# First-layer expert weights loaded per slot from HBM into four buffers, in place of a resident copy

## What was changed

The first-layer weights are no longer loaded at the start, and DVE no longer copies them. SP reads the slot's expert number and loads that expert's 640 KB from HBM into one of four slot buffers; the load for slot s waits until the first product of slot s-4 is done. PE waits for that load. The lines on DVE that find `slot_expert` move ahead of those that write the gather and scatter indices, so that they run while PE forms the token numbers. The wait for resident weights now counts the 12 loads of the second layer only.

```diff
--- before.py
+++ after.py
@@ -70,10 +70,9 @@
             return stack.enter_context(nc.semaphore(name))
 
 
-        w1_sb = sb("w1_sb", [P, E, KT, HID])
         w2_sb = sb("w2_sb", [P, E, HT, D])
 
-        slot_w1 = sb("slot_w1", [P, 2, KT * HID])
+        slot_w1 = sb("slot_w1", [P, AHEAD, KT * HID])
         b1_rows = sb("b1_rows", [E * HT, P])
         b1T = sb("b1T", [P, E * HT])
         b2_bc = sb("b2_bc", [P, E * D])
@@ -272,7 +271,7 @@
         gathered = [sem("gathered_%d" % n) for n in range(AHEAD)]
         rows_turned = sem("rows_turned")
         rows_copied = sem("rows_copied")
-        w1_ready = sem("w1_ready")
+        w1_loaded = [sem("w1_%d_loaded" % n) for n in range(AHEAD)]
         hidden_done = sem("hidden_done")
         y_biased = sem("y_biased")
         hidden_relu = sem("hidden_relu")
@@ -319,7 +318,6 @@
                          b2.rearrange("e d -> (e d)").rearrange("(a n) -> a n", a=1).to_broadcast([P, E * D])
                          ).then_inc(small_loaded, 16)
             for e in range(E):
-                sp.dma_start(w1_sb[:, e], w1[e].rearrange("(k p) i -> p k i", p=P)).then_inc(weights_loaded, 16)
                 sp.dma_start(w2_sb[:, e], w2[e].rearrange("(c p) d -> p c d", p=P)).then_inc(weights_loaded, 16)
 
             sp.wait_ge(zeros_ready, 1)
@@ -332,6 +330,25 @@
                 else:
                     sp.wait_ge(last_z_done, r - (TILES - HALVES) + 1)
                 sp.dma_start(normed_rows[r * P:(r + 1) * P, :], z_sb[:, r, :]).then_inc(z_stored, 16)
+
+            w1_rows = w1.rearrange("e (k p) i -> p e k i", p=P)
+
+            def load_w1(s, buf):
+
+                if not isinstance(s, int) or s >= AHEAD:
+                    sp.wait_ge(hidden_done, s - AHEAD + 1)
+                e = sp.value_load(slot_expert[0:1, bass.ds(s, 1)], min_val=0, max_val=E - 1)
+                sp.dma_start(slot_w1[:, buf, :].rearrange("p (a k i) -> p a k i", a=1, k=KT),
+                             w1_rows[:, bass.ds(e, 1), :, :]).then_inc(w1_loaded[buf], 16)
+
+            sp.wait_ge(experts_known, 1)
+            for s in range(AHEAD):
+                load_w1(s, s)
+            with sp.Fori(1, SLOTS // AHEAD) as i:
+                for j in range(AHEAD):
+                    load_w1(i * AHEAD + j, j)
+            for s in range(SLOTS // AHEAD * AHEAD, SLOTS):
+                load_w1(s, s % AHEAD)
 
             sp.wait_ge(sum_landed, 16 * SLOTS)
             for b in range(B):
@@ -561,17 +578,17 @@
                     last = nc.tensor.transpose(zT_ps[:, k, :], rows_sb[:, buf, k * P:(k + 1) * P], ident[:])
                 last.then_inc(rows_turned, 1)
 
-            def first_product(s, odd):
+            def first_product(s, odd, buf, nth):
 
                 pe.wait_ge(rows_copied, s + 1)
-                pe.wait_ge(w1_ready, s + 1)
+                pe.wait_ge(w1_loaded[buf], nth * 16 + 16)
 
                 if not isinstance(s, int) or s >= 2:
                     pe.wait_ge(hidden_relu, s - 1)
                 for c in range(HT):
                     for k in range(KT):
                         last = nc.tensor.matmul(
-                            hT_ps[odd][:, c, :], slot_w1[:, odd, k * HID + c * P:k * HID + (c + 1) * P],
+                            hT_ps[odd][:, c, :], slot_w1[:, buf, k * HID + c * P:k * HID + (c + 1) * P],
                             zT_sb[:, k, :], start=(k == 0), stop=(k == KT - 1))
                 last.then_inc(hidden_done, 1)
 
@@ -592,26 +609,27 @@
 
             keep_warm(6, 8)
             pe.wait_ge(experts_known, 1)
-            pe.wait_ge(weights_loaded, 32 * E)
+            pe.wait_ge(weights_loaded, 16 * E)
             turn_rows(0, 0, 0)
             keep_warm(6, 1)
-            first_product(0, 0)
+            first_product(0, 0, 0, 0)
             turn_rows(1, 1, 0)
 
             pe.wait_ge(chosen_done, 2)
             nc.tensor.matmul(mix_ps, ones_f[:], row_weight[:], start=True, stop=True).then_inc(counts_done, 1)
 
-            def step(s, odd, buf, nth):
-
-                first_product(s, odd)
-                turn_rows(s + 1, buf, nth)
+            def step(s, odd, buf, nth, next_buf, next_nth):
+
+                first_product(s, odd, buf, nth)
+                turn_rows(s + 1, next_buf, next_nth)
                 second_product(s - 1, 1 - odd, expert_of(s - 1))
 
-            step(1, 1, 2 % AHEAD, 2 // AHEAD)
+            step(1, 1, 1, 0, 2, 0)
             with pe.Fori(0, (SLOTS - 3) // AHEAD) as i:
                 for j in range(AHEAD):
-                    step(i * AHEAD + 2 + j, j % 2, (3 + j) % AHEAD, i + (3 + j) // AHEAD)
-            first_product(SLOTS - 1, 0)
+                    step(i * AHEAD + 2 + j, j % 2, (2 + j) % AHEAD, i + (2 + j) // AHEAD,
+                         (3 + j) % AHEAD, i + (3 + j) // AHEAD)
+            first_product(SLOTS - 1, 0, (SLOTS - 1) % AHEAD, (SLOTS - 1) // AHEAD)
             second_product(SLOTS - 2, 1, expert_of(SLOTS - 2))
             second_product(SLOTS - 1, 0, expert_of(SLOTS - 1))
 
@@ -1014,13 +1032,6 @@
                 token_1[:].rearrange("p (a k) r -> p a (k r)", a=1).to_broadcast(pair_slots)).then_inc(places_done, 1)
 
             landed(nc.vector.tensor_add(end_slot[:], first_slot[:], slots_of[:]))
-
-            dve.wait_ge(tokens_done, 1)
-            nc.vector.tensor_scalar(gather_idx[:], token_ps, -1.0, 0.0, ALU.add, ALU.max).then_inc(indices_done, 1)
-            landed(nc.vector.tensor_scalar(empty[:], token_ps, 0.0, spare_1[:], ALU.is_equal, ALU.mult))
-            nc.vector.scalar_tensor_tensor(out=scatter_idx[:], in0=token_ps, scalar=-1.0, in1=empty[:],
-                                           op0=ALU.add, op1=ALU.add).then_inc(indices_done, 1)
-
             slot_e = [P, SLOTS, E]
             landed(nc.vector.tensor_tensor(
                 passed, slot_no[:].rearrange("p (s a) -> p s a", a=1).to_broadcast(slot_e),
@@ -1029,23 +1040,16 @@
             nc.vector.tensor_scalar(slot_expert[:], slot_expert_f[:], float(E - 1), None, ALU.min).then_inc(
                 experts_known, 1)
 
+            dve.wait_ge(tokens_done, 1)
+            nc.vector.tensor_scalar(gather_idx[:], token_ps, -1.0, 0.0, ALU.add, ALU.max).then_inc(indices_done, 1)
+            landed(nc.vector.tensor_scalar(empty[:], token_ps, 0.0, spare_1[:], ALU.is_equal, ALU.mult))
+            nc.vector.scalar_tensor_tensor(out=scatter_idx[:], in0=token_ps, scalar=-1.0, in1=empty[:],
+                                           op0=ALU.add, op1=ALU.add).then_inc(indices_done, 1)
+
+
             def expert_of(s):
                 return dve.value_load(slot_expert[0:1, bass.ds(s, 1)], min_val=0, max_val=E - 1)
 
-            w1_flat = w1_sb[:].rearrange("p e k i -> p (e k i)")
-
-            def copy_w1(s, odd, e):
-
-
-                if not isinstance(s, int) or s >= 2:
-                    dve.wait_ge(hidden_done, s - 1)
-                nc.vector.tensor_copy(slot_w1[:, odd, :], w1_flat[:, bass.ds(e * (KT * HID), KT * HID)]
-                                      ).then_inc(w1_ready, 1)
-
-            dve.wait_ge(experts_known, 1)
-            dve.wait_ge(weights_loaded, 32 * E)
-            copy_w1(0, 0, expert_of(0))
-            copy_w1(1, 1, expert_of(1))
             dve.wait_ge(mix_exp_done, 1)
             landed(nc.vector.reduce_sum(row_max[:], mix[:], AX_X))
             landed(nc.vector.reciprocal(row_max[:], row_max[:]))
@@ -1073,18 +1077,14 @@
                 nc.vector.tensor_scalar(y_sb[:, odd, :], y_sb[:, odd, :], weight[:, bass.ds(e, 1)], None, ALU.mult
                                         ).then_inc(y_ready, 1)
 
-            copy_w1(2, 0, expert_of(2))
+            dve.wait_ge(experts_known, 1)
+            dve.wait_ge(small_loaded, 160)
             finish_slot(0, 0, expert_of(0))
-            copy_w1(3, 1, expert_of(3))
             finish_slot(1, 1, expert_of(1))
-            with dve.Fori(1, (SLOTS - 3) // 2) as i:
-                copy_w1(i * 2 + 2, 0, expert_of(i * 2 + 2))
+            with dve.Fori(1, SLOTS // 2) as i:
                 finish_slot(i * 2, 0, expert_of(i * 2))
-                copy_w1(i * 2 + 3, 1, expert_of(i * 2 + 3))
                 finish_slot(i * 2 + 1, 1, expert_of(i * 2 + 1))
-            copy_w1(SLOTS - 1, 0, expert_of(SLOTS - 1))
-            for s in range(SLOTS - 3, SLOTS):
-                finish_slot(s, s % 2, expert_of(s))
+            finish_slot(SLOTS - 1, 0, expert_of(SLOTS - 1))
 
 
             for b in range(B):
```

## The computation

```python
E, K = (12, 3)          # experts, experts per token
H, I = (256, 640)       # width, hidden width; x is [4, 256, 256]
logits = x @ Wr + br
probs = softmax(logits)
top_vals, top_idx = top_k(probs, K)
ew = softmax(top_vals)
out = zeros_like(x)
for e in range(E):
    sel = top_idx == e
    mask = sel.any(axis=-1)
    w_e = sum(where(sel, ew, 0.0)) / maximum(sel.sum(), 1)
    h = relu(x @ w1[e] + b1[e])      # w1[e]: 256 x 640 f32
    h = h @ w2[e] + b2[e]            # w2[e]: 640 x 256 f32
    out = out + mask[..., None] * (w_e * h)
pooled = out.mean(axis=1)
phi = sigmoid(relu(pooled @ Wp1 + bp1) @ Wp2 + bp2)
return out * (1.0 - (phi > 0.7)[:, :, None] * 0.8)
```

## The kernel as it stood

| what | value |
|---|---|
| time, median of 3 runs | 300.48 us (300.0 to 301.69) |
| span of the profiled execution | 297.0 us (its own time is not recorded apart from the span) |
| PE busy | 231.0 us (78%) |
| DVE busy | 144.5 us (49%) |
| POOL busy | 116.2 us (39%) |
| ACT busy | 98.2 us (33%) |
| DVE copies of first-layer weights, L1042 | 35, 32.8 us busy, mean 940 ns |
| gather indices written (L1019), first gather issued | 90.57, 91.06 us from the span's start |
| `slot_expert` written (L1029) | 92.35 us |
| first product of slot 0 starts, its duration | 95.05 us, 2.50 us |
| chain that ended last, by engine | PE 48%, DVE 27%, DMA 14%, issue 5% |

### Its profile

How to read it: one execution, slowest core, us unless ns; L and a number is a source line. 1 busy time by engine, 2 the same in 40 slices (tenths; PEclk the granted TensorE clock), 3 DMA queues, 4 the chain that set the end, 5 groups by cost and what they waited for, 6 DMA issues and landing times.

```text
span 297.0 us, 5142 instructions
## 1 busy us (share of the span) xinstructions
PE 231.0 (78%) x1394; PEld 192.5 (65%) x1395; DVE 144.5 (49%) x461; ACT 98.2 (33%) x296; POOL 116.2 (39%) x109
## 2 busy tenths in 40 slices
PE   8601318299419998999999999999999999899861
PEld 4301317164215987978898988988989879787350
DVE  0899999998586232333333333323332423322024
ACT  4480634243310423233333324342424242331000
POOL 8004141410006056454646455555554563624200
PEclk9955755557956999999999999999999999999975
DMA  6899999931101023324242424242424243232344
GB/s 179 261 359 371 371 371 370 375 112 35 36 0 50 23 35 47 62 35 71 36 70 35 68 38 71 35 60 46 71 35 62 44 53 53 37 51 24 40 133 141
DMA packets 26231, 32.45 MB, mean 109 GB/s; under 512 B 4177, under 2 KB 21901, under 8 KB 26093
## 3 DMA queue, kind: packets, MB, share of 16 engines
q1 hardware_dynamic: 19501, 23.15, 23.2%
q0 software_dynamic: 6720, 9.18, 19.7%
HBM read 24.46 MB, written 7.86 MB: 109 GB/s over the span
## 4 chain that ended last, share of the span: by engine, by line
PE 48%; DVE 27%; DMA 14%; issue 5%; POOL 2%; SPq 1%; ACT 1%; DVEq 0%; POOLq 0%
PE ps L584 22%; PE ps L573 20%; DVE work_sb L851 10%; DVE top L868 9%; DMA expert_sum<-shared,scatter_idx 6%; DMA zT_all<-normed_rows,gather_idx 5%; PE ps L561 3%; DMA x_sb<-in_x_dram 2%; POOL expert_sum L418 2%; DMA zT_all<-expert_sum 1%; PE ps L429 1%; DVE stats L771 1%; DVE shared L1071 1%; DVE shared L1073 1%; PE ps L512 1%
## 5 line engine op out<-in xcount | busy, mean ns | idle before, releaser
L418 POOL DMA_INDIRECT expert_sum<-shared,scatter_idx x35 | 60.3, 1722 | 81.4 <-DVE shared L1073 76.8
L584 PE MATMUL ps<-w_sb,shared 128*128 x350 | 83.6, 386 | 7.5 <-issue 7.1
L573 PEld LDWEIGHTS ps<-shared,slot_w 128*128 128x128 f32 x700 | 83.5, 192 | 2.8 <-ACT shared L729 1.1
L573 PE MATMUL ps<-shared,slot_w 128*128 128x128 f32 x700 | 84.0, 275 | 0.6 <-ACT shared L729 0.6
L584 PEld LDWEIGHTS ps<-w_sb,shared 128*128 128x128 f32 x350 | 63.7, 190 | 20.2 <-issue 12.7
L1071 DVE TENSOR_TENSOR shared<-ps,b_bc 128x256 f32<-128x256 f32 x35 | 14.9, 425 | 90.3 <-DMA expert_sum<-shared,scatter_idx 55.1
L738 ACT ACTIVATE shared<-ps,b1T 128x128 f32<-128x128 f32 x175 | 48.9, 371 | 18.2 <-issue 15.4
L381 POOL DMA_INDIRECT zT_all<-normed_rows,gather_idx x35 | 35.2, 1007 | 36.2 <-DVE gather_idx L1019 25.8
L729 ACT COPY shared<-ps 128x256 f32<-128x256 f32 x35 | 13.0, 372 | 107.0 <-PE ps L561 107.0
L1042 DVE COPY slot_w<-w_sb 128x1280 f32 x35 | 32.8, 940 | 23.5 <-issue 22.7
L471 PE MATMUL ps<-a_sb,ident 128*128 128x256 f32 x12 | 6.8, 671 | 34.6 <-POOL a_sb L396 34.6
(11 more groups left out here) (158 smaller groups left out, 146.5 us busy)
## 6 DMA issues: line engine op xcount, KB each, us to landing
w_sb<-in_L_ffn_w_dram SPq DMA_DIRECT2D x24, 640.0 KB, 10.8
b_bc<-in_L_ffn_b_dram SPq DMA_DIRECT2D x1, 1536.0 KB
expert_sum<-zeros SPq DMA_DIRECT2D x1, 1152.0 KB, 12.5
x_sb<-in_x_dram SPq DMA_DIRECT2D x1, 1024.0 KB, 5.9
normed_rows<-x_sb SPq DMA_DIRECT2D x8, 128.0 KB, 2.2
zT_all<-expert_sum SPq DMA_DIRECT2D x4, 256.0 KB, 3.6
out_dram<-x_sb SPq DMA_DIRECT2D x4, 256.0 KB, 2.3
zT_all<-normed_rows,gather_idx POOLq DMA_INDIRECT x35, 2.9
```

The costliest lines, as they stand in the source:

```text
L418: nc.gpsimd.indirect_dma_start(out=expert_sum[:, :], out_offset=bass.IndirectOffsetOnAxis(ap=scatter_idx[:, s:s + 1], axis=0), in_=y_sb[:, ...
L573: last = nc.tensor.matmul(hT_ps[odd][:, c, :], slot_w1[:, odd, k * HID + c * P:k * HID + (c + 1) * P], zT_sb[:, k, :], start=(k == 0), sto ...
L584: last = nc.tensor.matmul(y_ps[odd], hT_sb[:, odd, c, :], w2_flat[:, bass.ds(e * (HT * D) + c * D, D)], start=(c == 0), stop=(c == HT - 1))
```

## Expected

TensorE was taken to bound the slot stage (busy 29.06 of 30 us). 300.5 us plus 7 for stretched gathers and scatters plus 1 at the start gave 308.5 us, with 80% between 299.5 and 320 us.

## Timing with the edit

Change in run time: +10.4%.

The changed kernel takes 330.88 us (median of 4 runs) against 300.24 us. One of its four runs (335.95 us) fell into a slower state, so the ratio is taken from the other three (329.81 to 331.55 us): 1.104 times as long, 95% interval 1.099 to 1.109. The span of the profiled execution is 328.4 us against 297.0, 31.4 us more.

A forecast was written before the change was run, and what follows sets the result against it.

The forecast's parts named there:

- The copies that leave VectorE, and the early loads that vanish, give nothing by themselves: Slot stage and early stretch: removing copies (some 0.9 us a slot) and 7.9 MB of early weight traffic gains nothing.
- The sum has no term for a first product that waits for its load: Slot stage: 0.655 MB of weights a slot, 1.8 us of all 16 DMA engines in every 5; no product wait counted.
- Gathers and scatters are nearly critical, and the load stretches each by 0.5 to 1.2 us: Slot stage: gathers have some 0.6 us to spare, scatters 0.9 us; each is stretched by 0.5 to 1.2 us.
- Of this, 0.1 to 0.5 us a slot is left behind the slack: Slot stage: stretch beyond the spare time costs 0.1 to 0.5 us a slot; 0.2 us over 33 slots is 7 us.
- The load's packets fall into just these transfers: Slot stage: the load, triggered when a first product ends, moves its packets during the gathers and scatters.
- The start costs 1 to 2 us: Before slots 0 and 1: first gather and weights share engines with three further loads (2.6 MB, 7 us), 1 to 2 us more.
- The strongest way to the other side: Slot stage: added packets fit between others and GpSimd issues scatters sooner, 298.5 us; chance of faster by over 0.5%: 0.12.

## Review

### Why the prediction was wrong

Main cause of the outcome: the load is triggered by the end of a first product, so it is issued within 0.8 us of a scatter, slot after slot. The two move together on the DMA engines, the scatter lands in 5.1 us instead of 4.0, and since a scatter waits for the one before it to land and goes out 0.77 us after that (in 26 of 34 intervals exactly so), the slot period goes from 5.05 to 5.85 us. Over the 34 intervals between scatters that is 27.2 of the 31.4 us by which the profiled span grew. It is first of all the moment: with the loads triggered by the ReLU that follows that product, and nothing else changed, the kernel took 303.1 us with every byte still loaded; with the loads of the loop left out, 300.2 us. The amount counts where the two meet: with half the bytes the kernel took 310.2 us (the place of the loads had moved too), and a scatter with its load 0.6 to 0.9 us behind it took 4.5 to 4.8 us instead of 5.6 to 5.9.

The points of the prediction:

- **The copies that leave VectorE, and the early loads that vanish, give nothing by themselves.** Nearly right. VectorE is busy 39.97 of 40 us in the early stretch before and after. The copies did have a small price: without them and without loads in the loop, GpSimd issues a scatter in 1.59 us instead of 1.80, and the loop is 2.9 us shorter. The Trainium skill, "SBUF — State Buffer", section "SBUF: two separate sides", states that GpSimd cannot write the descriptors of its DMAs while VectorE runs a copy that holds the port they share; the shorter issue agrees with it.
- **The sum has no term for a first product that waits for its load.** Rightly left out: no wait for the slot weights stands among the waits of the profile after; the load lands in 4.2 us and has four buffers.
- **Gathers and scatters are nearly critical, and the load stretches each by 0.5 to 1.2 us.** Right, in mechanism and size: scatters 4.0 to 5.1 us, gathers 2.9 to 3.8. The Trainium skill, "DMA: Bandwidth & Descriptors", section "Issuing engines are not separate DMA queues", states that DMAs started by SyncE and GpSimd end up on the same 16 engines and interleave there; the longer landing of scatters and gathers beside a load agrees.
- **Of this, 0.1 to 0.5 us a slot is left behind the slack (0.2 us used for the sum, 7 us in all).** This is the step that failed: 0.80 us was left, 27.2 us in the loop instead of 7. The slack of the scatters was read as 0.9 us, from a landing 4.0 us after the issue (at 155.3) to the next issue (at 156.23). But when GpSimd waits for a landing, it issues only 0.77 us after it. The true slack was 5.05 - 4.0 - 0.77 = 0.3 us on average (0.16 us in the slot that was read), and 1.1 us of stretch less 0.3 is the 0.8 us measured. By the prediction's own stretch of 0.5 to 1.2 us, the sum with this slack would have been 0.2 to 0.9 us a slot, 7 to 31 us. The 80% range ended at 320 us, which is about what 0.5 us a slot gives: its upper end rested on the wrong slack.
- **The load's packets fall into just these transfers.** Right, but the prediction did not ask what keeps them there. Once the scatter is the bottleneck, the products of TensorE run at the scatters' pace, and the load that they trigger keeps its place beside the scatter, from 0.5 us ahead to 0.8 us behind over 27 slots. Where the same loads were added to the kernel before, each waiting also for the load before it, the place drifted: one stretch of 30 us lost nothing at 188 GB/s, and 13 of the 15 us that the loop lost lie in four slots in which a load met a gather; the kernel took 314.8 us.
- **The start costs 1 to 2 us.** Right for what the loads do, but the clock had no term, and the first scatter is 4.2 us late. (The 2.6 MB and 7 us named with it are those of all four loads; the three further ones are 2.0 MB.) Beside four loads the first gather lands in 4.3 instead of 3.0 us, and the turn of its rows starts 1.7 us later (95.84 against 94.17). The rest goes with the granted clock of TensorE: it stays at 0.50, the lower of its two levels, until 102 us, where the kernel before had 0.98 in 94 to 98 us, and the first product takes 4.64 instead of 2.50 us. In the kernel with the later trigger, whose first four loads are the same, the clock was at 0.93 in that stretch, the first product took 2.50 us and the first scatter was 1.6 us late. Why the clock rose late in one and early in the other is not shown. With the loads of the loop left out most of this came back by the end of the loop.
- **The strongest way to the other side, 298.5 us, if the packets fit between the others.** They nearly fit: that is what the later trigger does (303.1 us). They do not by themselves.

Two theories of the study fell on the way. That the bytes alone set the cost was refuted by the added loads and by the later trigger. That the loss needs the chain of scatters was refuted by letting two scatters be under way: they landed in 3.8 us, the load met the gathers instead (5.2 us to land), and the kernel took 339.9 us. A trigger 0.8 us later took the meeting to the gathers too, 345.2 us, of which an estimated 17 us come from a lower granted clock (the second products were busy 101.5 us in all instead of 84.2).

With the late trigger 3.9 us remain (303.1 us against 299.23). The profiled spans differ by 3.1 us: 1.6 us at the start and 1.5 us in the loop; from the last scatter to the end both take 20.2 us, and the other 0.8 us is within the spread of the runs. Against the kernel without loads in the loop, its loop is 4.4 us longer (173.3 against 168.9), and nine of its scatters, whose load leads by only 0.4 to 0.6 us, still take 4.2 to 4.6 us. Whether a still later trigger would save them was not run.

### What to carry to other kernels

A new transfer on shared DMA engines is costed by its place in the period and by whose landing it delays, before its bytes: the same 22.9 MB cost 31, 16, 46 (17 of them an estimate for the clock) or 4 us with four different triggers or rules of waiting, at a DMA share of 0.5 to 0.75. Look for the stretch of the period in which the DMA engines are idle, and choose the trigger so that the load's packets, which here moved from 1.0 to some 3.7 us behind its issue, fall into it. When the slack of a chain is read from a timeline in which its wait is not the last to end, count the time from the landing to the next issue (here 0.77 us) as part of the chain and not as slack; it is not seen in that timeline.

### What the runs showed of the hardware

- From a scatter's landing to the next scatter's issue on GpSimd 0.77 us pass (0.73 us of "issue" in the chain), while from VectorE's data being ready to the issue it takes 0.28 us where that came last (155.95 to 156.23 in the kernel before). The slack of 0.9 us in the prediction held these 0.77 us.
- A scatter whose 640 KB load was issued 0.39 us behind it took 5.73 us to land; one whose load was issued 0.37 us ahead of it, 4.63 us. In the kernel with the late trigger a scatter took 4.2 to 4.6 us where the load led by 0.4 to 0.6 us and 3.9 us (median) where it led by 0.8 us or more. With the load 1.6 us or more behind the scatter (two scatters under way) the scatter took 3.8 us and the gather 5.2 us.
- In the changed kernel TensorE waited for gathers 22 times, 0.6 us on average, and its granted clock stayed at 1.00 from 110 to 300 us. With the trigger 0.8 us later it waited 17 times, 1.3 us on average (1.6 us at most from 150 to 210 us), and the clock was 0.94 and 0.89 in the two 30 us stretches of that time.
- Packets of a 640 KB load issued by SyncE moved from 1.0 us behind its issue; the row packets of a scatter issued by GpSimd from 2.2 us behind its issue with no load near, 3.2 us (median) in the changed kernel.
